# A vision tower on one core: half transposes in the token prelude, a difference taken in a PSUM bank, and a bank ring with skipped places

### What does this kernel compute?

```python
# tokens: x holds C as (8, 256 channels, 64, 2); L = 256
A = -exp(inv_A_real) + 1j * A_imag; dtA = A * exp(log_dt)[:, None]
dA = (1 + dtA / 2) / (1 - dtA / 2)
V = exp(log(dA)[:, :, None] * arange(L))                 # powers of dA
h = 2 * einsum('chn,hnl->chl', C * B[None], V).real      # (8, 256, 256)

x = layernorm(h); mu, var = mean(x), var(x)              # normed twice
z = (x - mu) / sqrt(var + 1e-5) * norm_w + norm_b
q, k, v = split(z @ qkv_w.T + qkv_b)                     # attention over channels
h = h + (softmax(q.T @ k / 16) applied to v) @ proj_w.T + proj_b + x

x = layernorm(h); xp = x shifted by one token
xr, xk = mu_r * x + (1 - mu_r) * xp, mu_k * x + (1 - mu_k) * xp
h = h + sigmoid(xr @ W_r.T) * (square(relu(xk @ W_k.T)) @ W_v.T)

x = layernorm(h); d = 0.5 * (left + right neighbour) - x
xxx = tanh((x + d * maa_x) @ w1)                         # 5 groups of 32
m = einsum('btfm,fmd->fbtd', xxx.reshape(.., 5, 32), w2) # the five mixing products
xw, xk, xv, xr, xg = (x + d * (maa_f + m[f]) for f in 5)
r, k, v, g = xr @ W_r.T, xk @ W_k.T, xv @ W_v.T, silu(xg @ W_g.T)
w = -exp(decay + tanh(xw @ dw1) @ dw2)                   # cumulated, clipped, exp'd
y = two-sided linear attention of 16 heads of (r, k, v, w)
h = h + (groupnorm(y) * ln_w + ln_b) * g @ W_o.T

x = layernorm(h)
h = h + (silu(x @ w_gate.T) * (x @ w_up.T)) @ w_down.T   # int weights / 127
```

### Which lines change?

- Prelude: ScalarE's doubled copies go. The 128 partitions of a turned block come from two matmuls against the identity, each writing 64 of them (`half_block_t`). Tables are made once instead of twice on VectorE; ScalarE's copies over 64 partitions become copies over 128 with a sign per partition. The first four groups of coefficients are turned first, the other four later. GpSimd makes all the high powers, in two halves; the cross product of the last chunk goes to VectorE.
- The second norm of the first layer is worked out from the statistics of the first; `base` has its sum in ScalarE's apply instead of a GpSimd addition.
- `xT0`: the difference of a token and the one before is taken by VectorE in the PSUM bank of the transpose (GpSimd did it in SBUF), and the two mixed inputs read it there; the bank is held until then.
- The low-rank projection's last 32 columns are made in two halves of the tokens, side by side; the mixing products go round over row groups.
- The bank ring: a half used 54 places of a ring of 7; two places are skipped in each, so that it is 56. The fill starts at place 4.

```diff
@@ -76,22 +76,22 @@

 HALF = [("ff", "yT"), ("mix", "mixA"), ("next", "qk"), ("mix", "low"), ("ff", "head_var"), ("mix", "mixB"),
         ("next", "scores"), ("ff", "head_root"), ("ff", "head_norm"), ("mix", "decay"), ("next", "vT"),
-        ("mix", "value"), ("next", "probsT"), ("mix", "query"), ("ff", "gatedT"), ("next", "attT"), ("ff", "mix_out"),
+        ("skip", "skip0"), ("mix", "value"), ("next", "probsT"), ("mix", "query"), ("ff", "gatedT"), ("next", "attT"), ("ff", "mix_out"),
         ("mix", "key"), ("mix", "factors"), ("mix", "gate"), ("next", "attn_out"), ("ff", "apply4"), ("mix", "keys"),
-        ("ff", "xT2"), ("mix", "state"), ("mix", "blocks0"), ("next", "apply2"), ("ff", "gate_up0"), ("next", "xT0"),
+        ("ff", "xT2"), ("skip", "skip1"), ("mix", "state"), ("mix", "blocks0"), ("next", "apply2"), ("ff", "gate_up0"), ("next", "xT0"),
         ("mix", "values"), ("mix", "blocks1"), ("ff", "gate_up1"), ("early", "norm0"), ("next", "ffn_kr"),
-        ("mix", "blocks2"), ("next", "ffn_v"), ("mix", "blocks3"), ("ff", "gate_up2"), ("early", "apply0"),
-        ("early", "base"), ("early", "norm1"), ("mix", "y0"), ("mix", "y1"), ("next", "apply3"), ("next", "xT1"),
-        ("mix", "y2"), ("early", "apply1"), ("mix", "y3"), ("ff", "down"), ("next", "lowrank"), ("early", "hT")]
+        ("mix", "blocks2"), ("next", "ffn_v"), ("mix", "blocks3"), ("ff", "gate_up2"), ("early", "apply1"),
+        ("early", "apply0"), ("early", "base"), ("mix", "y0"), ("mix", "y1"), ("next", "apply3"), ("next", "xT1"),
+        ("mix", "y2"), ("mix", "y3"), ("ff", "down"), ("next", "lowrank"), ("early", "hT")]
 MIXES = {"mixA": (0, 1, 2), "mixB": (3, 4)}
-FILL = [("norm0", 0), ("apply0", 0), ("norm1", 0), ("norm0", 1), ("apply1", 0), ("hT", 0), ("apply0", 1), ("qk", 0),
-        ("scores", 0), ("vT", 0), ("norm1", 1), ("base", 0), ("probsT", 0), ("apply1", 1), ("attT", 0),
+FILL = [("norm0", 0), ("norm0", 1), ("apply1", 0), ("apply0", 0), ("hT", 0), ("apply1", 1), ("qk", 0),
+        ("scores", 0), ("vT", 0), ("base", 0), ("apply0", 1), ("probsT", 0), ("attT", 0),
         ("attn_out", 0), ("hT", 1), ("apply2", 0), ("xT0", 0), ("ffn_kr", 0), ("ffn_v", 0), ("qk", 1), ("base", 1),
         ("apply3", 0), ("vT", 1), ("xT1", 0), ("scores", 1), ("lowrank", 0), ("probsT", 1), ("mixA", 0), ("attT", 1),
         ("low", 0), ("mixB", 0), ("decay", 0), ("attn_out", 1), ("key", 0), ("value", 0), ("query", 0), ("factors", 0),
         ("apply2", 1), ("gate", 0), ("keys", 0), ("xT0", 1), ("values", 0), ("state", 0), ("blocks0", 0),
-        ("ffn_kr", 1), ("norm0", 2), ("blocks1", 0), ("apply0", 2), ("ffn_v", 1), ("blocks2", 0), ("apply3", 1),
-        ("norm1", 2), ("blocks3", 0), ("xT1", 1), ("y0", 0), ("y1", 0), ("base", 2), ("y2", 0), ("apply1", 2),
+        ("ffn_kr", 1), ("norm0", 2), ("blocks1", 0), ("apply1", 2), ("ffn_v", 1), ("blocks2", 0), ("apply3", 1),
+        ("apply0", 2), ("blocks3", 0), ("xT1", 1), ("y0", 0), ("y1", 0), ("base", 2), ("y2", 0),
         ("y3", 0), ("hT", 2), ("lowrank", 1)]
...
@@ -148,40 +148,47 @@
 NB = 8
 RING = 7
 Y_BANK = 7
+SKIPS = ("skip0", "skip1")
+START = {"first": 4, "loop": 0, "tail": 0, "last": 0}
 FIRST, USES = {}, {}
 for _seg, _steps in SEGMENTS.items():
-    _n = 0
+    _n, _used = START[_seg], [0] * NB
     for _s, _u, _offset in _steps:
+        if _s in SKIPS:
+            _n += 1
+            continue
         assert (_seg, _s, _u, _offset) not in FIRST
-        FIRST[_seg, _s, _u, _offset] = _n
-        _n += RESULTS[_s]
-    USES[_seg] = [sum(1 for _k in range(_n) if _k % RING == b) for b in range(NB)]
-
-
-EARLY_W = 6
-PRE = ([f"c{k}" for k in range(2 * 2 * B // 4)] + ["low0", "start", "w0", "low1", "w1", "low2", "w2", "low3", "w3",
-                                                  "w4", "w5", "high5", "high6", "late", "high7"])
+        _places = []
+        for _ in range(RESULTS[_s]):
+            _used[_n % RING] += 1
+            _places.append((_n % RING, _used[_n % RING]))
+            _n += 1
+        FIRST[_seg, _s, _u, _offset] = _places
+    USES[_seg] = _used
...
+EARLY_W = 5
+PRE = ["c0", "c1", "c2", "c3", "low0", "w0", "start", "w1", "low1", "w2", "low2", "w3", "low3", "w4", "high5", "c4",
+       "high6", "z6", "c5", "high7", "z7", "c6", "c7"]
...
+        for name, o, i in WEIGHTS[3:] + WEIGHTS[:3]:
             if name == "qkv":
                 qt = arena[0][:, flat[0]:flat[0] + T * LO].rearrange("p (t l) -> p t l", t=T)
-                q01 = arena[0][:, flat[0] + T * LO:flat[0] + T * LO + 2 * T].rearrange("p (l t) -> p l t", l=2)
             nat[name] = carve(0, (o // P) * i)

         c_nat = carve(1, B * TT * NS * 2).rearrange("p (b t n c) -> p b t n c", b=B, t=TT, c=2)
-        zn = carve(1, 8 * 2 * TT * 2 * NS).rearrange("p (k c t d n) -> p k c t d n", k=8, c=2, t=TT, d=2)
-        gap = carve(1, 2048)
+        zn = carve(1, 8 * 2 * TT * NS).rearrange("p (k c t n) -> p k c t n", k=8, c=2, t=TT)
+        gap = carve(1, 4096)
...
@@ -615,25 +628,24 @@
                 link(pl.memset(xT[u][:, :, :], 0.0))
             pl.memset(neg_half[:, :], -0.5).then_inc(consts_made, 1)

-            def high_powers(j):
+            def high_powers(h):

                 for k in (6, 7):
                     a = 1 << (k - 5)
-                    ts = slice(j * QUARTER, (j + 1) * QUARTER)
-                    zr, zi = (z_high[k][:, c, ts].unsqueeze(2).to_broadcast([P, QUARTER, a - 1]) for c in range(2))
+                    ts = slice(h * HALF_T, (h + 1) * HALF_T)
+                    zr, zi = (z_high[k][c][:, ts].unsqueeze(2).to_broadcast([P, HALF_T, a - 1]) for c in range(2))
                     x1, x2 = e1[:, ts, 1:a], e2[:, ts, 1:a]
-                    t1, t2, t3, t4 = (x[:, 0:QUARTER * (a - 1)].rearrange("p (t a) -> p t a", t=QUARTER)
-                                      for x in pool_t)
+                    t1, t2 = (x[:, 0:HALF_T * (a - 1)].rearrange("p (t a) -> p t a", t=HALF_T) for x in pool_t)
                     pl.tensor_tensor(t1, x1, zr, ALU.mult)
-                    pl.tensor_tensor(t2, x2, zi, ALU.mult)
-                    pl.tensor_tensor(t3, x2, zr, ALU.mult)
-                    link(pl.tensor_tensor(t4, x1, zi, ALU.mult))
-                    pl.tensor_tensor(e1[:, ts, a + 1:2 * a], t1, t2, ALU.add)
-                    last = pl.tensor_tensor(e2[:, ts, a + 1:2 * a], t3, t4, ALU.subtract)
+                    link(pl.tensor_tensor(t2, x2, zi, ALU.mult))
+                    link(pl.tensor_tensor(e1[:, ts, a + 1:2 * a], t1, t2, ALU.add))
+                    pl.tensor_tensor(t1, x2, zr, ALU.mult)
+                    link(pl.tensor_tensor(t2, x1, zi, ALU.mult))
+                    last = pl.tensor_tensor(e2[:, ts, a + 1:2 * a], t1, t2, ALU.subtract)
                     if k == 6:
                         link(last)
...

-            pool.wait_ge(high_copied, 3)
+            pool.wait_ge(high_copied, 5)
             high_powers(0)
             for c in range(2):
                 pl.memset(cross[c][:, :, :, 0:1], 0.0)
+            for name in ("c5", "c6", "c7"):
+                b, v = pre(name)
+                pool.wait_ge(emptied[b], v)
             cross_product(0)
+            cross_product(1)
             high_powers(1)
-            for i in range(1, CHUNKS):
-                if i == CHUNKS // 2:
-                    pool.wait_ge(e_by_dve, 1)
+            for i in range(2, CHUNKS - 1):
                 cross_product(i)
             pool.wait_ge(weights_in[0], 16)
...
+                sh, rs = shift[u][:, 0:TT], rstd[u][:, 0:TT]
+                pl.tensor_scalar(sh, meanvar[u][:, :, 0], -1.0, 1.0, ALU.mult, ALU.mult)
+                chain_.link(p, pl.tensor_scalar(rs, meanvar[u][:, :, 1], LN_EPS, 1.0, ALU.add, ALU.mult))
+                chain_.link(p, pl.tensor_tensor(rs, rs, neg_half[:, 0:TT], ALU.pow))
+                pl.tensor_tensor(sh, sh, rs, ALU.mult).then_inc(rstd_ready[u], 1)

             def norm0(p):
-                rstd_of(p, 0)
-
-            def norm1(p):
-                rstd_of(p, 1)
+
+                u, v = stat_at(p, 0)
+                pool.wait_ge(var_ready[u], v)
+                apart(pool, "pool")
+                mean, var = meanvar[u][:, :, 0], meanvar[u][:, :, 1]
...
@@ -763,18 +782,11 @@
                 act.wait_ge(full[b], v)
                 ac.activation(dst, banks[b][:, :] if src is None else src, ACT.Copy).then_inc(emptied[b], 1)

-            ac.activation(bq[:, :, :, :], b_nat.rearrange("p t n c -> p t c n"), ACT.Copy).then_inc(b_turned, 1)
-            act.wait_ge(c_in, 32)
-            for c in range(2):
-                for d in range(2):
-                    ac.activation(cd[:, c, :, :, d, :], c_nat[:, :, :, :, c], ACT.Copy).then_inc(c_doubled, 1)
-
             def start_table():
                 b, v = pre("start")
                 act.wait_ge(full[b], v)
...
                 act.wait_ge(full[b], v)
-                if k > 5:
```

(152 more changed lines are left out.)

174 lines of the change are left out of this document (81 added, 93 removed).

### What does the profiler show before the change?

One profiled execution on the slowest core, in us unless ns is written; L12 is line 12 of the kernel. 1 busy time (PEld: TensorE's weight loads), 2 busy tenths in 40 slices (PEclk: granted clock), 3 DMA queues, 4 the chain that ended last, 5 costly groups with the idle time before them and its releaser, 6 DMA issues.

```text
span 651.0 us, 12001 instructions
## 1 busy us (share of the span) xinstructions
PE 550.6 (85%) x4345; PEld 431.7 (66%) x4345; DVE 456.6 (70%) x969; ACT 272.2 (42%) x594; POOL 235.6 (36%) x327
## 2 busy tenths in 40 slices
PE   2627876498679999999999999999989999975897
PEld 2427863266556867677777767776878677854776
DVE  6899802237878885979497959785977697586642
ACT  5835362322553534354335424542554254223420
POOL 2088701324543343424334432542354324035000
PEclk9958996889889999999999999999999999987999
DMA  8802320101010001000100010000000000000000
GB/s 254 239 1 48 71 51 0 16 2 17 0 18 2 1 2 34 0 3 0 35 1 0 1 32 1 0 0 17 1 1 2 18 1 1 3 16 1 1 18 16
DMA packets 29908, 14.97 MB, mean 23 GB/s; under 512 B 18536, under 2 KB 28448, under 8 KB 29856
## 3 DMA queue, kind: packets, MB, share of 16 engines
q1 hardware_dynamic: 29856, 14.30, 8.6%
HBM read 10.11 MB, written 4.19 MB: 22 GB/s over the span
## 4 chain that ended last, share of the span: by engine, by line
PE 38%; DVE 33%; issue 14%; ACT 8%; POOL 4%; DMA 1%; DVEq 0%; SPq 0%; POOLq 0%; ACTq 0%
PE bank L1533 10%; PE bank L1525 10%; PE bank L1695 5%; DVE arena L1233 4%; PE bank L1517 3%; DVE arena L1276 2%; PE bank L1552 2%; DVE arena L1303 2%; ACT arena L867 2%; ACT arena L972 2%; PE bank L1605 2%; DVE arena L1295 2%; DVE arena L1104 2%; DVE bank L1103 2%; PE bank L1728 2%
## 5 line engine op out<-in xcount | busy, mean ns | idle before, releaser
L1525 PE MATMUL bank<-arena,weightsT 128*128 128x256 f32 x640 | 155.2, 394 | 5.8 <-DVE arena L1233 5.0
L1533 PE MATMUL bank<-weightsT,arena 128*128 128x256 f32 x576 | 137.3, 389 | 15.5 <-DVE arena L1337 7.9
L1525 PEld LDWEIGHTS bank<-arena,weightsT 128*128 128x128 f32 x640 | 121.3, 195 | 32.2 <-issue 7.7
L1533 PEld LDWEIGHTS bank<-weightsT,arena 128*128 128x128 f32 x576 | 109.6, 194 | 37.0 <-DVE arena L1233 10.1
L706 POOL TENSOR_TENSOR arena<-arena,xT 128x512 f32<-128x512 f32 x40 | 46.6, 1190 | 93.1 <-DVE arena L1276 93.1
L669 POOL TENSOR_SCALAR shift<-meanvar 128x2 f32<-128x2 f32 x40 | 7.7, 191 | 174.1 <-DVE meanvar L1177 159.7
L1337 DVE COPY_PREDICATED arena<-above,bank 128x256 f32<-128x256 int32 x128 | 46.2, 437 | 14.1 <-ACT arena L972 13.7
L1517 PE MATMUL bank<-ident,arena 128*128 128x128 f32 x224 | 36.2, 290 | 22.5 <-ACT arena L867 16.4
L1233 DVE SCALAR_TENSOR_TENSOR arena<-arena,vec,xT 128x256 f32<-128x256 f32 x32 | 42.1, 1372 | 16.0 <-POOL arena L694 16.0
L1491 PE MATMUL bank<-arena 128*64 128x32 f32 x1024 | 34.2, 232 | 22.3 <-POOL arena L643 18.7
L972 ACT ACTIVATE arena<-bank 128x256 f32<-128x256 f32 x128 | 38.7, 389 | 33.4 <-PE bank L1695 33.4
(11 more groups left out here) (186 smaller groups left out, 917.2 us busy)
## 6 DMA issues: line engine op xcount, KB each, us to landing
generated_tokens<-out_sb SPq DMA_DIRECT2D x16, 128.0 KB, 2.4
tokens_in<-generated_tokens SPq DMA_DIRECT2D x16, 128.0 KB, 2.9
out<-out_sb SPq DMA_DIRECT2D x8, 256.0 KB, 2.2
arena<-in_x SPq DMA_DIRECT2D x2, 512.0 KB, 4.8
arena<-in_L_attn_qkv_w SPq DMA_DIRECT2D x1, 768.0 KB, 7.7
arena<-in_L_ffn_w_gate SPq DMA_DIRECT2D x1, 768.0 KB, 8.8
arena<-in_L_ffn_w_up SPq DMA_DIRECT2D x1, 768.0 KB, 10.4
arena<-in_L_ffn_w_down SPq DMA_DIRECT2D x1, 768.0 KB, 9.8
```

The costliest lines, as they stand in the source:

```text
L1525: last = mm(bank2(b)[:, ft, :], w(name, kt, c0 + ft * P, P), x[:, kt, :], start=(kt == 0), stop=(kt == FT - 1))
L1533: last = mm(bank2(b)[:, tt, :], x(kt, tt), w(name, kt, 0, D), start=(kt == 0), stop=(kt == kts - 1))
```

### How long did it take before?

| what | value |
|---|---|
| time, median of 3 runs | 653.03 us (649.44 to 656.75) |
| the profiled execution: time, span of the trace | 652.75 us, 651.0 us |
| TensorE busy, instructions | 550.6 us (85%), 4345 |
| VectorE, ScalarE, GpSimd busy | 456.6 us, 272.2 us, 235.6 us |
| TensorE / VectorE busy in 250 to 330 us | 77.37 / 58.72 us, granted clock 1.00 |
| TensorE / VectorE busy in 330 to 410 us | 76.56 / 65.14 us, granted clock 1.00 |
| TensorE / VectorE busy in 570 to 651 us | 63.13 / 46.46 us, granted clock 0.94 |
| two inputs of the gated layer, VectorE L1233, SBUF operands | 32 instructions, mean 1,372 ns |
| mixing inputs, VectorE L1276, first operand in a bank | 80 instructions, mean 477 ns |
| TensorE's wait from 120 us on for L1233 | 5.0 us, twice |
| first powers made, VectorE's chain of powers begins | 25.72 us |
| last chunk's matmuls end | 80.80 us |
| first token statistics reach GpSimd | 94.69 us |

### Faster or slower?

Change in run time: -3.1%.

| kernel | median | runs | ratio to the kernel before, 95% interval |
|---|---|---|---|
| before | 652.54 us | 649.44 to 656.75 us | |
| changed | 631.28 us | 630.47 to 633.41 us | 0.9691 (0.9665 to 0.9718) |

The forecast was 633 us. In a second measurement the changed kernel took 634.39 us, at a ratio of 0.9729 (0.9705 to 0.9753); the experiments on the changed kernel are read against that figure.

What follows compares the result with a forecast made beforehand. TensorE was taken to bound the kernel from about 176 to 570 us. Sum: 653 - 13 (mixing, low-rank tail) - 4 (waits) - 6 (fill) + 3 (prelude) = 633 us, 8 in 10 between 617 and 646.

Steps and rivals of the forecast that it cites:

- TensorE sets the pace in the halves: From about 176 to 570 us TensorE bounds the kernel, busy 77.4 of each 80 us at full clock, VectorE under 66.
- Mixing by row groups: Five low-rank products alternating between row groups: a sequence's 20 instructions fall from 3.7 to 2.1 us.
- 13 us term: TensorE's mixing and halved low-rank tail: 12 us over the six middle half rounds, about 1 us over the two outer ones.
- The tail of the low-rank projection: Halving this tail on TensorE gives perhaps 0.4 us more a sequence.
- Waits given back: TensorE's 5.0 us wait for VectorE instructions supposed to contend with GpSimd in SBUF; 4 us back, with merged norms and joined ring.
- Merged norms: In the fill the second norm's round goes, about 3 us; with the second sequence and shorter residual sum about 6 us.
- Prelude: ScalarE's 4.23 us doubling goes, but GpSimd makes all high powers, two sets of about 8 us; last chunk about 3 us later.
- Joined ring: PSUM bank ring: counted with the bank difference and merged norms in the 4 us of waits back, no size of its own.
- The slow case, 661 us: GpSimd's powers and doubled transposes delay chunks some 10 us, held bank costs TensorE the mixing's saving; slower given 0.05.

### Why the total was right, and why three terms of it were not

The main cause of the gain is that four VectorE instructions of a half, the two mixed inputs of the gated layer, went from 5.8 to 1.7 us. Before, they read two SBUF operands while GpSimd made its values step, and three of them ended 0.3 us behind one of GpSimd's (1.47, 1.49 and 2.57 us; the fourth took 0.47 once GpSimd was through). The copies that empty PSUM banks stood behind them in VectorE's queue, so TensorE waited 1.3 us in each half, 7.9 us in all between 190 and 560 us, and 2.3 us for the inputs themselves at one place in the fill. With the difference of neighbouring tokens moved from GpSimd to VectorE and into the PSUM bank, and nothing else changed, the kernel took 641.1 instead of 653.3 us, and the time from the second sequence's mixing to the last's (six halves) fell from 374.4 to 363.4 us, where the whole change makes it 361.4. The listed waits are 7.9 of these 11.0 us; the other 3.0 lie in TensorE's products with the layers' weights, which stand on both sides of the wait and took 204.0 instead of 207.0 us in the six halves, counted from the end of the instruction ahead of each.

- **TensorE sets the pace in the halves: held.** It is busy for 58.8 of 59.9 us of a half of the changed kernel, and with its wait of 1.3 us gone a half fell from 62.4 to 60.6 us on average, where the bank difference was the only change.
- **Mixing by row groups, forecast at 1.6 us a sequence and most of a 13 us term: fell.** With the old order put back the kernel took 635.0 us, against 634.4 for the whole change, and a sequence's first three products take 1.15 us either way, the other two 1.14 at full clock. So a sequence's mixing, put at 3.7 us before and 2.1 after, took some 2.3 us all along, but for two sequences of before in which a bank came free 1 us late. The step that failed was reading busy time divided by the count, 0.163 and 0.283 us an instruction, as a rate. Those are short bursts, in which the last instruction's 0.37 us counts in full, and the two groups overlap each other, so that the same microseconds were counted twice; the start times in the trace of the kernel before show the row groups running side by side already.
- **The tail of the low-rank projection, forecast at 0.4 us: held** by the trace, 13.2 to 10.0 us over seven sequences, counted from the end of the instruction ahead of each. In the time its share does not stand clear of the noise: with the old projection put back the kernel was 1.6 us slower, with intervals that overlap.
- **Waits given back, forecast at 4 us: mis-sized.** The mechanism, two SBUF operands beside GpSimd, was named, and the wait of 5.0 us was read, but only as the wait for these instructions. Of it 2.7 us were at a place where the four took 1.67 us and GpSimd ran nothing beside them, and 2.3 us of that wait stay in the changed kernel. The larger cost was one step further, in the copies queued behind the four: the wait list had it as 7.9 us for another VectorE line. With the fill the bank difference alone is worth 12 us, by its interval 10 to 15.
- **What the forecast did not see: order.** In the halves the bank is not even needed. With the difference written to SBUF by VectorE the four stay at 1.67 us, since GpSimd, rid of its own difference, has finished the values step by then. With GpSimd's difference kept and only the values step moved ahead of it, they are at 1.67 us too. The bank matters where GpSimd still runs beside them, at one place in the fill: 4.93 us from SBUF, 1.66 us from the bank. The Trainium skill, in "SBUF — State Buffer", section "Who interferes with whom", says that a VectorE instruction with two SBUF inputs contends with a GpSimd instruction that reads SBUF, and that one with at most one SBUF input, outside the two-port modes, does not. These two numbers agree.
- **Merged norms, forecast at 6 us: held in kind, smaller in size.** Alone they brought the first mixing product 4.3 us forward and the kernel from 653.3 to 649.5 us. The first profile of the whole change has it 7.3 us forward, but 2.6 of these are the clock's, and luck: the query and key product took 3.70 us there, 6.34 before, 6.37 in the second profile of the same kernel, and 5.4 to 6.8 us in every profile but that one.
- **Prelude, forecast at 3 us later: fell, and it started from a wrong mark.** The 80.80 us taken as the end of the last chunk's matmuls is where one piece of the chain ends; the last two chunks ran on to 85.42 us. In the changed kernel they end at 84.86 us in one profile and at 87.1 in another; over all profiles the new prelude ends its chunks at 84.9 to 87.1 us and the old one at 85.4 to 86.5, so neither a gain nor the 3 us shows. The powers began at 23.33 and not at 25.72 us, and GpSimd at 29.50 and not at 34.17, ahead of its two sets of 9 us (forecast at 8).
- **Joined ring (two places skipped in a half, so that the PSUM banks go round without a jump where a segment begins), counted among the waits:** with the old ring the changed kernel took 634.6 us, against 634.4.
- **The slow case, 661 us:** it does not come out of its own terms. With the chunks 10 us late instead of 3, and the 13 us of the mixing term lost, the sum gives 653. The last chunk came no later than 87.1 us, and TensorE waited nowhere in the six halves for the two inputs.

So 633 us came out by luck: an overrated term for TensorE's products (13 us, of which about 3 came by the trace) stood in for an underrated one for waits (4 us, of which about 12 came), and 3 us charged to the prelude, which did not come, for a gain from the norms that was 2 us smaller. What stays open is the drain: it takes 80.1 to 85.0 us with the same instructions, at a granted clock of 0.94 to 0.86, and a kernel that gained 11 us in the halves by the swap of GpSimd's steps gave back 4.8 us there. Which edit meets which clock was not settled. It is not the edit alone: two profiles of the changed kernel have 80.4 and 82.5 us, and its two medians, 631.3 and 634.4 us, differ too.

### What carries over to other kernels?

When an instruction is three times slower at one place than elsewhere, look at what the neighbouring engine does in exactly those microseconds, and follow its queue one step on: the price may stand in the wait list under the line behind it. Before moving an operand, try the order of steps, as a swap in a list can take the two apart; at one place in the fill, though, the swap made TensorE wait 4.8 us for the inputs instead of 2.3, and with the difference in the bank that wait was gone. Don't divide the busy time of short bursts by their count to get a rate: compare start times of consecutive instructions.

### What was unexpected of the hardware?

TensorE ran products of different row groups side by side although the program listed them one after another: in the old order, with four instructions of one group in a row, the first instructions of the three groups started within 27 ns. The last two products of a sequence can be told apart by the names of their weights, and their starts alternate in the kernel before, though it lists all four of the first (`maa_w2a`) ahead of the second (`maa_w2b`):

```profile
155.06 0.48 PE L1619 MATMUL bank<-arena,maa_w2a 32*128 32x256 f32 x1
155.07 0.48 PE L1619 MATMUL bank<-arena,maa_w2b 32*128 32x256 f32 x1
155.38 0.37 PE L1619 MATMUL bank<-arena,maa_w2a 32*128 32x256 f32 x1
155.39 0.37 PE L1619 MATMUL bank<-arena,maa_w2b 32*128 32x256 f32 x1
```

The granted clock decides some microseconds at the ends, and the same order of work does not always meet the same clock. In the first profile of the changed kernel the query and key product ran at 2.4 GHz (granted clock 1.00) and took 3.70 us; in the second everything up to it came some 2 us later, TensorE had been as busy, and the product took 6.4 us, for the most part at 1.2 GHz (granted clock 0.58 over the product). The windows of TensorE (us, busy, granted clock, DMA) from the end of the chunks to the product, first and second profile:

```profile
86.00:90.00 4.00, 3.78 (x27) 1.00 0.40 83
90.00:94.00 4.00, 3.73 (x26) 1.00 0.33 52
94.00:96.50 2.50, 1.66 (x12) 1.00 0.00 0
96.50:99.60 3.10, 0.64 (x5) 1.00 0.00 0
```

```profile
88.20:92.20 4.00, 3.78 (x26) 1.00 0.39 81
92.20:96.20 4.00, 3.90 (x26) 1.00 0.34 54
96.20:98.70 2.50, 1.74 (x12) 1.00 0.00 0
98.70:101.80 3.10, 0.74 (x5) 0.76 0.00 0
```

Up to the last line they are alike; the clock fell in one and not in the other, and no run here tells why.
